# Masked low-rank products transposed by VectorE in 32 by 32 squares instead of by TensorE, with the B factors laid out by sample and loaded twice

### Which function is being tuned?

```python
def lora_add(base, inp, A, B):                 # A, B gathered by sample
    t = einsum('bri,bni->bnr', A[idx], inp)
    return base + einsum('bor,bnr->bno', B[idx], t) * 0.5
gate = lora_add(x @ W_gate.T, x, A_gate, B_gate)       # 512 -> 1376
up   = lora_add(x @ W_up.T,   x, A_up,   B_up)
act  = silu(gate) * up
x    = x + lora_add(act @ W_down.T, act, A_down, B_down)   # 1376 -> 512
x    = x + einsum('bct,bcd->bdt', x, W_mix[cond])          # per sample, 32 x 32
```

### Which lines change?

Three transposes by TensorE per tile go away. VectorE's `transpose` works in squares of 32 by 32, each where it stands; with the mask laid out as (sample, two copies, rank), the square of a sample's 32 rows and its 32 columns is the only one that isn't zero, so the squares need not move. The mask's first copy has -0.5 and its second +0.5. The B rows follow: partitions 32s to 32s+31 hold the 16 rows of sample s twice, once for the high part and once for the low part, so each row of B is in memory twice and is loaded twice. ScalarE now rounds all 128 partitions, and VectorE makes (raw x of_lo) - rounded in place: minus the high part where of_lo is 0, the low part where it is 1. `b_raw` has one buffer in place of two halves, and the down part of B has a tile and a load of its own. VectorE masks and transposes `t` ahead of the split of the last activations, and the split of the transposed `td` moves up on ScalarE and VectorE.

```diff
-        b_raw = sb("b_raw", [P, BROW])
+        b_raw = sb("b_raw", [P, 2 * F])
+        b_dn_raw = sb("b_dn_raw", [P, H])
...
             def load_b(tile, which, first=False):
-                if not first:
-                    sp.wait_ge(bd_done, tile.times(1, -1))
+                if not first:
+                    sp.wait_ge(b_done, tile.times(NS))
                 for s in range(SAMPLES):
-                    at = SR * tile.parity + RANK * s
-                    sp.dma_start(b_raw[at:at + RANK, :],
-                                 b_all[bass.ds(which[s], 1)].rearrange("a r n -> (a r) n")
-                                 ).then_inc(b_ld[tile.parity], 16)
+                    sp.dma_start(b_raw[2 * RANK * s:2 * RANK * (s + 1), :],
+                                 b_all[bass.ds(which[s], 1), :, 0:2 * F].rearrange("a r n -> (a r) n")
+                                 ).then_inc(b_ld, 16)
+
+            def load_b_down(tile, which, first=False):
+                if not first:
+                    sp.wait_ge(bd_done, tile.times(1))
+                for s in range(SAMPLES):
+                    sp.dma_start(b_dn_raw[2 * RANK * s:2 * RANK * (s + 1), :],
+                                 b_all[bass.ds(which[s], 1), :, 2 * F:].rearrange("a r n -> (a r) n")
+                                 ).then_inc(bd_ld, 16)
...
             load_b(t0, of_t0, first=True)
+            load_b_down(t0, of_t0, first=True)
...
-            load_b(t0 + 1, of_t1, first=True)
+            load_b(t0 + 1, of_t1)
...
             def t_t(tile):
-                act.wait_ge(tt_mm, tile.times(1, 1))
-                hi(tt_hi[:], tt_ps).then_inc(tt_hi_done, 1)
+                act.wait_ge(tt_turned, tile.times(1, 1))
+                act.wait_ge(up_mm, tile.times(NS))
+                hi(tt_hi[:], tt_raw[:]).then_inc(tt_hi_done, 1)
...
+            def split_rows(dst, src):
+                return nc.vector.scalar_tensor_tensor(dst, src, of_lo[:, 0:1], dst.bitcast(F32), ALU.mult,
+                                                      ALU.subtract)
...
             def b_slice(tile, j):
-                half, other = b_half(tile)
                 dve.wait_ge(b_hi_done, tile.times(NS, j + 1))
-                lo(b_gu[other, :, gu_cols(j)],
-                   b_raw[half, 0:2 * F].rearrange("p (g f) -> p g f", g=2)[:, :, gu_cols(j)],
-                   b_gu[half, :, gu_cols(j)]).then_inc(b_done, 1)
+                split_rows(b_gu[:, :, gu_cols(j)], b_raw_cols(j)).then_inc(b_done, 1)
...
                 for g in range(2):
-                    for d in range(2):
-                        last = nc.vector.tensor_tensor(t_own[:, g, d, :], gu_ps[g][:, 0:SR], own[:], ALU.mult)
+                    last = nc.vector.tensor_tensor(t_own[:, g], both(gu_ps[g][:, 0:SR]), own[:], ALU.mult)
                 last.then_inc(t_done, 1)
+
+            def t_turn(tile, first=False):
+                dve.wait_ge(t_done, tile.times(1, 1))
+                if not first:
+                    dve.wait_ge(tt_done, tile.times(1))
+                nc.vector.transpose(tt_raw[:].rearrange("p g n -> p (g n)"),
+                                    t_own[:].rearrange("p g s d r -> p (g s d r)")).then_inc(tt_turned, 1)
...
                 mix(i - 1)
+                t_mask(i)
+                t_turn(i)
                 act_t(i - 1, 2)
-                t_mask(i)
                 t_t(i)
...
                 dense(i, 1, 0, head=head)
-                t_transpose(i, first=head)
                 if prev:
                     down(i - 1, 2, head=second, part=slice(0, 3))
...
                 dense(i, 2, 0, head=head)
-                if prev:
-                    td_transpose(i - 1)
                 dense(i, 2, 1, head=head)
...
+    b_all = np.concatenate([b_all, b_all], axis=1)
```

More of the change, by code:

```diff
@@ L71, in build @@
     ROWS = P // SAMPLES
-    RANK = b_all.shape[1]
+    RANK = b_all.shape[1] // 2
     SR = SAMPLES * RANK
@@ L125, in build @@
         at_lo = sb("at_lo", [P, 2, BATCH, P], F32R)
-        t_own = sb("t_own", [P, 2, 2, SR])
+        t_own = sb("t_own", [P, 2, SAMPLES, 2, RANK])
+        tt_raw = sb("tt_raw", [P, 2, P])
         tt_hi = sb("tt_hi", [P, 2, P], F32R)
         tt_lo = sb("tt_lo", [P, 2, P], F32R)
-        td_own = sb("td_own", [P, 2, SR])
+        td_own = sb("td_own", [P, SAMPLES, 2, RANK])
+        tdt_raw = sb("tdt_raw", [P, P])
         tdt_hi = sb("tdt_hi", [P, P], F32R)
         tdt_lo = sb("tdt_lo", [P, P], F32R)
-        own = sb("own", [P, SR])
+        own = sb("own", [P, SAMPLES, 2, RANK])
+        of_lo = sb("of_lo", [P, 1])
         ident = sb("ident", [P, P])
-        idx = sb("idx", [1, 2, indices.shape[2]], I32)
+        idx = sb("idx", [2, indices.shape[1]], I32)
         gu_ps = [bank(f"gu_ps{n}") for n in range(3)]
@@ L141, in build @@
         tr_ps = bank("tr_ps")
-        t_bank = bank("t_bank")
-        tt_ps = t_bank[:, 0:2 * P].rearrange("p (g n) -> p g n", g=2)
-        tdt_ps = t_bank[:, 2 * P:3 * P]
         idx_ld = sem("idx_ld")
@@ L149, in build @@
         a_ld = [sem(f"a_ld{n}") for n in range(2)]
-        b_ld = [sem(f"b_ld{n}") for n in range(2)]
+        b_ld = sem("b_ld")
+        bd_ld = sem("bd_ld")
         mix_ld = sem("mix_ld")
@@ L156, in build @@
         own_zero = sem("own_zero")
+        lo_set = sem("lo_set")
         own_set = sem("own_set")
@@ L182, in build @@
         t_done = sem("t_done")
-        tt_mm = sem("tt_mm")
+        tt_turned = sem("tt_turned")
         tt_hi_done = sem("tt_hi_done")
@@ L186, in build @@
         td_done = sem("td_done")
-        tdt_mm = sem("tdt_mm")
+        tdt_turned = sem("tdt_turned")
         tdt_hi_done = sem("tdt_hi_done")
@@ L228, in piece_of, with both, flat, b_raw_cols @@
             return (j * 2 + g) * HC + c
-        def b_half(tile):
-            return (slice(0, SR), slice(SR, P)) if tile.parity == 0 else (slice(SR, P), slice(0, SR))
+        def both(ap):
+            return ap.rearrange("p (s r) -> p s r", s=SAMPLES).unsqueeze(2).to_broadcast([P, SAMPLES, 2, RANK])
+        def flat(ap):
+            return ap.rearrange("p s d r -> p (s d r)")
+        def b_raw_cols(j):
+            return b_raw[:].rearrange("p (g f) -> p g f", g=2)[:, :, gu_cols(j)]
         def gu_cols(j):
@@ L267, in adapters @@
             def adapters(tile):
-                return [sp.value_load(idx[0:1, 0, bass.ds(tile.times(SAMPLES, s), 1)], min_val=0,
+                return [sp.value_load(idx[0:1, bass.ds(tile.times(SAMPLES, s), 1)], min_val=0,
                                       max_val=a_all.shape[0] - 1) for s in range(SAMPLES)]
@@ L280, in load_b @@
                 if not first:
-                    sp.wait_ge(bd_done, tile.times(1, -1))
+                    sp.wait_ge(b_done, tile.times(NS))
                 for s in range(SAMPLES):
-                    at = SR * tile.parity + RANK * s
-                    sp.dma_start(b_raw[at:at + RANK, :],
-                                 b_all[bass.ds(which[s], 1)].rearrange("a r n -> (a r) n")
-                                 ).then_inc(b_ld[tile.parity], 16)
+                    sp.dma_start(b_raw[2 * RANK * s:2 * RANK * (s + 1), :],
[8 more added lines that the diff above has]
+                                 ).then_inc(bd_ld, 16)
             def load_mix(tile, first=False):
-                which = [sp.value_load(idx[0:1, 1, bass.ds(tile.times(SAMPLES, s), 1)], min_val=0,
+                which = [sp.value_load(idx[1:2, bass.ds(tile.times(SAMPLES, s), 1)], min_val=0,
                                        max_val=w_mix.shape[0] - 1) for s in range(SAMPLES)]
@@ L347, in _, with step @@
             load_b(t0 + 2, of_t2)
-            def step(i, more=True, head=False):
+            load_b_down(t0 + 1, of_t1)
+            def step(i, more=True, head=False, last=False):
                 if more:
@@ L359, in step @@
                     load_b(i + 2, which)
+                if not last:
+                    load_b_down(i + 1, adapters(i + 1))
                 store(i - 1)
@@ L366, in _ @@
             step(Tile(0, TILES - 2), more=False)
-            step(Tile(0, TILES - 1), more=False)
+            step(Tile(0, TILES - 1), more=False, last=True)
             last = Tile(0, TILES - 1)
@@ L410, in b_slice @@
             def b_slice(tile, j, first=False):
-                half, _ = b_half(tile)
-                act.wait_ge(b_ld[tile.parity], tile.of_parity(16 * SAMPLES))
+                act.wait_ge(b_ld, tile.times(16 * SAMPLES, 16 * SAMPLES))
                 if not first:
                     act.wait_ge(up_mm, tile.times(NS, j + 1 - NS))
-                hi(b_gu[half, :, gu_cols(j)],
-                   b_raw[half, 0:2 * F].rearrange("p (g f) -> p g f", g=2)[:, :, gu_cols(j)]
-                   ).then_inc(b_hi_done, 1)
+                hi(b_gu[:, :, gu_cols(j)], b_raw_cols(j)).then_inc(b_hi_done, 1)
             def b_down(tile, first=False):
-                half, _ = b_half(tile)
```

(70 more changed lines are left out.)

### Where does the old version spend its time?

How to read it: one execution, slowest core, us unless ns; L and a number is a source line. 1 busy time by engine, 2 the same in 40 slices (tenths; PEclk the granted TensorE clock), 3 DMA queues, 4 the chain that set the end, 5 groups by cost and what they waited for, 6 DMA issues and landing times.

```text
span 980.3 us, 16647 instructions
## 1 busy us (share of the span) xinstructions
PE 961.5 (98%) x5527; PEld 868.8 (89%) x5527; DVE 461.9 (47%) x870; ACT 340.0 (35%) x611; POOL 0.9 (0%) x7
## 2 busy tenths in 40 slices
PE   6989999999999999999999999999999999999998
PEld 5779999899899899899899899899898999998897
DVE  4854445344445344455344454344454444454433
ACT  4643334333334232334232334233334233343221
POOL 0000000000000000000000000000000000000000
PEclk9899999999999999999999999999999999999999
DMA  8854432334432434432434422434422334423300
GB/s 234 242 113 86 93 74 69 79 56 92 92 70 66 85 56 92 92 69 59 91 57 92 92 62 67 81 67 92 91 62 68 74 74 92 85 61 75 58 23 21
DMA packets 47521, 81.03 MB, mean 83 GB/s; under 512 B 12337, under 2 KB 31794, under 8 KB 45458
## 3 DMA queue, kind: packets, MB, share of 16 engines
q1 hardware_dynamic: 47506, 80.84, 38.0%
HBM read 72.42 MB, written 8.39 MB: 82 GB/s over the span
## 4 chain that ended last, share of the span: by engine, by line
PE 94%; DMA 2%; DVE 2%; SPq 1%; issue 0%; ACT 0%; ACTq 0%
PE d_banks L815 28%; PE gu_ps L767 17%; PE gu_ps L765 16%; PE gu_ps L764 16%; PE gu_ps L779 4%; PE gu_ps L781 4%; PE tr_ps L790 4%; DMA stage<-in_w_down 1%; DMA b_raw<-in_b_all 1%; PE d_banks L834 1%; PE d_banks L836 1%; PE t_bank L744 1%; PE mix_ps L847 1%; PE mix_ps L846 1%; PE mix_ps L848 1%; DVE b_gu L554 1%
## 5 line engine op out<-in xcount | busy, mean ns | idle before, releaser
L764 PE MATMUL gu_ps<-wgu_hi,xt_hi 128*128 128x480 f32 x768 | 300.1, 391 | 2.2 <-issue 1.3
L767 PE MATMUL gu_ps<-wgu_hi,xt_lo 128*128 128x480 f32 x768 | 293.2, 382 | 0.0
L765 PE MATMUL gu_ps<-wgu_lo,xt_hi 128*128 128x480 f32 x768 | 292.2, 381 | 0.0
L386 ACT ACTIVATE at_hi<-tr_ps 128x384 fp32r<-128x384 f32 (+2 forms) x128 | 55.3, 459 | 323.1 <-PE tr_ps L790 323.1
L764 PEld LDWEIGHTS gu_ps<-wgu_hi,xt_hi 128*128 128x128 f32 x768 | 145.1, 189 | 24.9 <-DVE wgu_lo L554 2.0
L554 DVE TENSOR_TENSOR at_lo<-tr_ps,at_hi 128x384 fp32r<-128x384 f32 (+2 forms) x128 | 63.8, 519 | 216.0 <-ACT at_hi L386 212.1
L767 PEld LDWEIGHTS gu_ps<-wgu_hi,xt_lo 128*128 128x128 f32 x768 | 144.6, 188 | 22.5
L765 PEld LDWEIGHTS gu_ps<-wgu_lo,xt_hi 128*128 128x128 f32 x768 | 145.0, 189 | 20.2
L815 PE MATMUL d_banks<-wd_hi,at_hi 128*128 128x256 f32 (+2 forms) x704 | 156.8, 303 | 0.6 <-DVE wd_lo L554 0.6
L815 PE MATMUL d_banks<-wd_lo,at_hi 128*128 128x256 f32 (+2 forms) x704 | 150.9, 295 | 0.0
L815 PE MATMUL d_banks<-wd_hi,at_lo 128*128 128x256 f32 (+2 forms) x704 | 150.8, 295 | 0.0
(11 more groups left out here) (61 smaller groups left out, 660.6 us busy)
## 6 DMA issues: line engine op xcount, KB each, us to landing
b_raw<-in_b_all SPq DMA_DIRECT2D x128, 204.0 KB, 5.8
a_raw<-in_a_all SPq DMA_DIRECT2D x128, 152.0 KB, 2.3
xt_raw<-in_x_cols SPq DMA_DIRECT2D x32, 256.0 KB, 6.6
xr<-in_x_rows SPq DMA_DIRECT2D x32, 256.0 KB, 2.9
out<-xr SPq DMA_DIRECT2D x32, 256.0 KB, 6.8
stage<-in_w_down SPq DMA_DIRECT2D x8, 256.0 KB, 4.4
mix_raw<-in_w_mix SPq DMA_DIRECT2D x128, 4.0 KB, 2.4
stage<-in_w_gu SPq DMA_DIRECT2D x8, 240.0 KB, 6.6
```

Of the source, the lines that this page charges most:

```text
L386: return nc.scalar.activation(dst, src, ACT.Copy)
L764: nc.tensor.matmul(ps, xt_hi[:, p, c, :], w_hi, start=(c == 0), stop=False)
L765: nc.tensor.matmul(ps, xt_hi[:, p, c, :], w_lo, start=False, stop=False)
L767: last = nc.tensor.matmul(ps, xt_lo[:, p, c, :], w_hi, start=False, stop=(j == 0 and c == HC - 1))
```

### How long did it take before?

| | |
|---|---|
| median of 3 runs | 983.18 us (981.78 to 984.71) |
| span of the profiled execution | 980.3 us |
| TensorE matmul busy | 961.5 us (98%) |
| VectorE busy | 461.9 us (47%) |
| ScalarE busy | 340.0 us (35%) |
| DMA moved, share of the 16 engines | 81.03 MB, 38.0% |
| DMA rate in the first two of 40 slices | 234 and 242 GB/s |
| DMA mean rate over the span | 83 GB/s |
| TensorE in the chain that ended last | 94% |

### What was expected?

The prediction took TensorE, busy for 98% of the span, to bound the kernel. It summed 983.2 - 10.2 (transposes leaving the queue) + 4.5 (longer head) to about 977.5 us, between 972.5 and 982.

### Did it help?

The edit saved 0.96% of the run time.

The changed kernel took 974.13 us (median of 4 runs, 973.19 to 975.70) against 983.94 us for the kernel before in the same comparison: ratio 0.9904, with a 95% interval of 0.9888 to 0.9919. The profiled execution took 973.19 us, with a span of 971.2 us (before: 980.3).

The account below looks back on a forecast made before the run.

Parts of the forecast that it names:

- The mechanism: TensorE in each tile: busy for 98% of the span, waiting for nothing mid-tile, so whatever leaves its queue shortens the time.
- the loss in the first tile: Head: B's larger loads lengthen a chain through two transfers; part hides behind other engines' work, loss put at 4.5 us.
- three transposes left TensorE's queue: TensorE, every tile: three transposes leave, about 0.32 us per tile, 10 us off the path over 32 tiles.
- off the path: VectorE, 47% busy, takes the transposes over; TensorE has several microseconds of other work meanwhile; no new steady-state wait expected.
- The rival of 993 us: B lands after ScalarE's slot, delaying the activations' split 0.5 us in 32 tiles, +16 us; slower by over 0.3%: chance 0.09.
- The loss in the head: First tile's B has 0.59 MB more, 2.5 us at some 235 GB/s; second load as much again; partly hidden, 4.5 us.

### Why was the prediction right?

The forecast was 977.5 us, a gain of 5.7 us, with a range of 972.5 to 982 us. The kernel took 974.13 us against 983.94, so direction and range were right, and the gain, 9.8 us, was 1.7 times the forecast. The mechanism was right. What the forecast missed lies in two other terms: of the 9.1 us between the two profiled executions, the loss in the first tile was put 2.8 us too high, and a gain of 0.7 us at the end was not in the sum. Both errors have the same sign, so they did not hide each other.

Below, the landmark is VectorE's sum of the down projection and x, which every tile has once. The head is the time up to the first tile's landmark.

- **The main cause: three transposes left TensorE's queue.** The prediction read their cost from distances between starts (0.21 us for two, 0.11 us for one), not from their busy time of 0.27 us each, and came to 0.32 us per tile and 10 us in all. That was right. From landmark to landmark a tile takes 29.240 us in place of 29.573, 0.333 us less, and 30 tiles are 10.00 us shorter. With three idle transposes put back in the same places, without any wait, the kernel took 983.68 us (ratio to the kernel before 1.0002, 0.9992 to 1.0011) and 29.553 us per tile. So it is the time in the queue that counts, and not the hand-over to other engines.
- **VectorE has room for the work.** The prediction took it as off the path, since VectorE was busy for 47% and TensorE had several microseconds of other work between the mask and the adapter product. That was right: with each of VectorE's transposes made twice, VectorE worked 23 us more and the kernel took 974.96 us, 0.8 us more and within the scatter of the runs, while a tile took 29.240 us as before the doubling. The rival of 993 us, in which a late load of B holds up ScalarE in every tile, did not occur: B is issued 15.9 us before its use and lands in 5.6 us, and ScalarE waited for it once, in the first tile.
- **The loss in the head was the mis-sized term.** The prediction put 4.5 us on B's additional bytes, at 235 GB/s for 0.59 MB in each of two loads. The traces of the two kernels show 1.70 us: the first landmark stands at 75.27 us before and at 76.97 us after. The step that failed is to price these loads by bytes. (The 0.59 MB were too few besides: the 0.82 MB before held the down part, the 1.41 MB after don't, and the whole of B grew by 0.84 MB per tile, from 80.84 to 107.59 MB in 32 tiles. By that the loss would have come out still larger.) With half of the rows of the gate and up factors left out (0.70 MB in place of 1.41 MB per tile) the kernel took 974.44 us, as long as with all of them. With the same 16 rows of each sample on every second partition it took 967.65 us, and its loads landed in 3.1 us in place of 5.1. So at equal bytes the spread over partitions sets the landing time: the second copy of B brings more bytes, but its rows lie on other partitions, beside those of the first copy. In the kernel before, 64 partitions received 13.1 KB each; in the changed one 128 partitions receive as much, in two loads (11.0 and 2.0 KB). By the port map of the Trainium skill (page "SBUF — State Buffer", section "Door 1: The DMA port swizzle (why `[64,N]` ≈ `[32,N]`)") partitions 0 to 63 reach 8 ports and 0 to 127 reach 16, so that each port has the same load in both kernels; the landing times of 5.4 us before and 5.6 us after, for the 11.0 KB, agree with that roughly.
- **What remains of the head, 1.7 us, is not settled.** The traces show where it arises. ScalarE gets B of the first tile 0.82 us later (23.68 in place of 22.86 us), the second transfer in the chain, the last weights, ends 1.75 us later (53.23 in place of 51.48), 0.48 us of which are its own length, and TensorE's last wait of the head ends 2.02 us later (61.68 in place of 59.66). Issuing the first tile's load of B's down part 30 us later did not shorten it: the kernel took 975.42 us. The 1.7 us come from one execution of each kernel, and they scatter: with the same loads, the first landmark stood at 77.63 us in the run with idle transposes and at 78.23 us in the run with VectorE's transposes doubled. With half of the rows it stood at 78.19 us, 1.2 us later than in the changed kernel, although TensorE's last wait ended at nearly the same time (61.74 and 61.68 us); the mean granted clock from there to the landmark was 0.82 in place of 0.89.
- **The end gained 0.8 us that the sum had only in small part.** After the last tile there is no other work to hide a hand-over. Before, TensorE turned the last product only behind all matmuls of that stage, and then waited 0.69 us for VectorE's split:

```profile
973.38 0.28 PE L825 MATMUL t_bank<-ident,td_own 128*128 128x128 f32 x1
974.35 0.39 PE L834 MATMUL d_banks<-b_dn,tdt_hi 128*128 128x256 f32 x1 [0.69 <-DVE tdt_lo L554]
```

  Now the transpose and the split run beside those matmuls, and that wait is gone; 0.11 us of the 0.8 are the last transpose itself, which the forecast counted. Putting idle transposes back did not undo the gain at the end: from the last landmark but one to the end of the span passed 16.97 us, against 17.83 before the change and 17.03 after it.

### What carries over to other kernels?

On an engine that never waits, price an instruction by the distance between the starts of its neighbours, not by its busy time, and multiply by the count; here what left such a queue came back in full, because the engine that took the work had time and order to spare. Price a load by what each partition receives and by the range of partitions that it reaches, not by its bytes alone: here the second copy of the gate and up rows, on other partitions, lengthened the landing by 0.5 us (5.1 to 5.6), and spreading the same rows over more partitions shortened a load by two fifths. Look at the first and last tile by themselves: waits are not hidden there, and terms of 0.8 to 8 us lay there in these runs.

### What did the runs show of the hardware that was not expected?

- Sixteen rows of 11 KB per load, four loads together, landed in 5.1 us on neighbouring partitions and in 3.1 us on every second one; the DMA engines' share of the span fell from 41.4% to 30.3% with the same 85.04 MB in the same 53652 packets. So the same packets took longer, and the busy share of the DMA engines is no measure of the bytes moved.
- VectorE's transpose in squares of 32 took 446 ns for 128x256 and 313 ns for 128x128 float32 elements. A TensorE transpose of 128x128, shown as 270 ns busy, took 0.11 us of the queue. The Trainium skill, page "VectorE: DVE Perf Modes", section "The three transpose paths", gives 311 ns for VectorE and 390 ns for TensorE for 128x128 bf16 elements; VectorE's 313 ns here, for float32, are close to it, while TensorE's figure is not what a full queue pays here.
- A wait in the head cost more than its own length where TensorE's granted clock fell behind it. From the end of the last wait to the first landmark TensorE is busy throughout with the same work. Take three kernels: the one that loads half of the columns of the gate and up factors (965.22 us), the changed kernel, and the one that loads half of their rows (974.44 us). The stretch took 13.76, 15.29 and 16.45 us, at a mean granted clock of 1.00, 0.89 and 0.82 of 2.4 GHz; a mean below 1 is time spent at 1.2 GHz. The wait ahead of it was 2.45, 5.09 and 5.43 us. The length of that wait alone does not give the clock: a wait of 2.64 us, with 16 rows of each sample on every second partition, was followed by 0.89 and 15.26 us, and one of 7.25 us, with the first tile's down part of B issued later, by 0.88 and 15.30 us. The rows of 60 to 72 us (busy time of PE, PEld, DVE, ACT and POOL with counts, granted clock, DMA share, GB/s), in the same order:

```profile
60.00:72.00 12.00, 12.00 (x68) 10.69 (x67) 6.90 (x11) 6.11 (x11) 0.00 (x0) 1.00 0.27 75
...
60.00:72.00 12.00, 10.32 (x52) 9.67 (x53) 5.78 (x15) 3.87 (x8) 0.00 (x0) 0.86 0.72 158
...
60.00:72.00 12.00, 10.26 (x45) 9.70 (x46) 4.83 (x12) 3.01 (x6) 0.00 (x0) 0.72 0.66 101
```
